# Row maxima of cross-attention from 32-row products in three row tiles

### Which function is being tuned?

```python
def attention(q, k, v):
    scale = 1.0 / jnp.sqrt(jnp.asarray(HD, q.dtype))
    scores = jnp.einsum('bqhd,bkhd->bhqk', q, k) * scale
    probs = jax.nn.softmax(scores, axis=-1)
    return jnp.einsum('bhqk,bkhd->bqhd', probs, v)
q = rms_norm(linear(x, q_w, q_b), norm_q_w).reshape(B, L, NH, HD)
k = rms_norm(linear(ctx_txt, k_w, k_b), norm_k_w).reshape(B, -1, NH, HD)
img_x = attention(q, k_img, v_img)
txt_x = attention(q, k, v)
out = (txt_x + img_x).reshape(B, L, DIM)
```

### Which lines change?

The order of the seven pairs of parts is altered so that rows 0 to 31, 32 to 63 and 64 to 95 of `KS` each hold the first and the second part of the keys. A new tensor `QM` holds the first part of the queries twice in each of these three ranges. It is made by new steps `qm`, of 12 products and one ScalarE copy for each of 8 groups. A maximum product now contracts 32 rows of `QM` and `KS` in place of 112 of `QS` and `KS`, so the maxima are those of q0 x (k0 + k1); successive products use row tile 0, 32 and 64 in turn. Where the `mx` stand between the products of a step is as before; the `qx` steps, which fill `QS`, come later, and `qm` steps are put among them. Two small tensors of the expert gates move into `junk`.

```diff
--- before.py
+++ after.py
@@ -61,10 +61,14 @@
 XSTEP = NPH * KT_TILES
 
 
-PARTS = [(0, 0), (1, 0), (2, 0), (0, 1), (1, 1), (0, 2), (1, 2)]
-QSLOT = [(0, 3), (3, 5), (5, 7)]
+PARTS = [(0, 0), (1, 0), (0, 1), (1, 1), (0, 2), (1, 2), (2, 0)]
+QPAIR = [(0, 2), (2, 4), (4, 6)]
+QLAST = 6
 NPART = len(PARTS)
 KROWS = XD * NPART
+TILE = 2 * XD
+NTILE = 3
+MROWS = TILE * NTILE
 XROWS = KROWS + 2
 MAXN = N_TXT // 3
 MAX_CHUNKS = [(0, MAXN), (MAXN, MAXN), (2 * MAXN, MAXN), (N_TXT, N_IMG)]
@@ -194,10 +198,10 @@
         ev += context.next() + behind.get(i, [])
     while context.after:
         ev += context.next()
-    ev += [("o", 1, 0), ("o", 1, 1), ("v", NSTEP - 1), ("qx", 0, 0), ("qx", 0, 1)]
-    ev += [("o", 1, 2), ("qx", 0, 2), ("qx", 0, 3)] + some(8) + [("o", 1, 3)] + some(4) + [("x1", 1)]
-    ev += some(5) + [("xa", 1)] + some(2) + [("xT", 1)] + some(2) + [("q", 1), ("qsq", 1)]
-    ev += some(len(early)) + [("mred", 0), ("mpost", 0), ("qr", 1), ("wd", 0), ("wd", 1), ("wrd",), ("xb", 0), ("xb", 1)]
+    ev += [("o", 1, 0), ("o", 1, 1), ("v", NSTEP - 1), ("qm", 0, 0), ("qm", 0, 1)]
+    ev += [("o", 1, 2)] + some(7) + [("o", 1, 3)] + some(5) + [("x1", 1)] + some(3) + [("qx", 0, 0), ("qx", 0, 1)]
+    ev += some(3) + [("xa", 1)] + some(3) + [("xT", 1)] + some(3) + [("q", 1), ("qsq", 1)]
+    ev += some(len(early)) + [("mred", 0), ("qm", 0, 2), ("qm", 0, 3), ("mpost", 0), ("qr", 1), ("wd", 0), ("wd", 1), ("wrd",), ("xb", 0), ("xb", 1)]
 
 
     mid = {s: [] for s in range(XSTEP)}
@@ -210,8 +214,9 @@
             (mid if part == 0 else end)[s0 + at].append(e)
         end[s1 - 1] += [("mred", ph)]
         end[s1] += [("mpost", ph)]
-    for at, steps in ((2, [("qx", 1, 0), ("qx", 1, 1)]), (4, [("qx", 1, 2), ("qx", 1, 3)])):
-        end[at] += steps
+    for at, e in ((1, ("qx", 0, 2)), (2, ("qx", 0, 3)), (4, ("qm", 1, 0)), (5, ("qm", 1, 1)), (6, ("qx", 1, 0)), (7, ("qx", 1, 1)),
+                  (11, ("qm", 1, 2)), (12, ("qm", 1, 3)), (14, ("qx", 1, 2)), (15, ("qx", 1, 3))):
+        mid[at].append(e)
     for ph in range(NPH - 1):
         mid[KT_TILES * (ph + 1) + 2] += [("otr", ph)]
     for at, steps in ((30, [("atr", 0)]), (32, [("oproj", 0)]), (33, [("ln3", 0)]), (35, [("cT", 0)])):
@@ -243,8 +248,8 @@
 SCHEDULE = schedule()
 
 
-MISC1 = dict.fromkeys(("ct", "kv", "kt", "xT", "q", "qx", "mx", "mpost"), (6, 7))
-MISC3 = dict.fromkeys(("mx", "mpost", "xT", "q", "qx", "otr", "atr", "oproj", "cT"), (4, 5, 7))
+MISC1 = dict.fromkeys(("ct", "kv", "kt", "xT", "q", "qm", "qx", "mx", "mpost"), (6, 7))
+MISC3 = dict.fromkeys(("mx", "mpost", "xT", "q", "qm", "qx", "otr", "atr", "oproj", "cT"), (4, 5, 7))
 BANKS = [MISC1 | dict.fromkeys(("xt", "ak", "aq", "vt", "v"), (4, 5)) | {"s": (0, 1), "t": (2, 3)},
          MISC1 | {"v": (4,), "o": (5,), "s": (0, 1), "t": (2, 3), "mx": (0, 1, 2, 3)},
          MISC3 | {"st": (0, 2), "gu": (0, 2), "router": (7,), "dn": (4, 5)}]
@@ -314,6 +319,7 @@
         xn = sb("xn", [P, NT, D])
         qraw = sb("qraw", [P, NT, D])
         qres = xn
+        QM = sb("QM", [MROWS, 2, 2, 4, P], BF16)
         qparts = sb("qparts", [P, NT, NH, NPART, XD], BF16)
         sumsq_q = sb("sumsq_q", [P, NT])
         q_rstd = sb("q_rstd", [P, NT])
@@ -385,8 +391,7 @@
             w3p = [sb(f"w3p{k}", [P, 2, 3, FT, F], F32R, stack=sc) for k in range(W_OWN)] + w3p
             logit = sb("logit", [P, NT, E], stack=sc)
             prob = sb("prob", [P, NT, E], stack=sc)
-            beats = sb("beats", [P, NT, E, E], stack=sc)
-            ties = sb("ties", [P, NT, E, E], stack=sc)
+            beats, ties = (junk[:, i * NT * E * E:(i + 1) * NT * E * E].rearrange("p (t i j) -> p t i j", t=NT, i=E) for i in range(2))
             rank = sb("rank", [P, NT, E], stack=sc)
             gate = sb("gate", [P, NT, E], stack=sc)
             top = sb("top", [P, NT], stack=sc)
@@ -693,6 +698,15 @@
                         mm = pe.matmul(dst[0:KROWS, h * P:(h + 1) * P], qparts[:, u, 4 * g + h, :, :].rearrange("p i d -> p (i d)"),
                                        identb[:, :], start=True, stop=True)
                     mm.then_inc(done, 1)
+                elif kind_ == "qm":
+
+                    u, g = arg
+                    pe.wait_ge(q_parts, 3 * u + 1)
+                    for h in range(4):
+                        for r in range(NTILE):
+                            mm = pe.matmul(dst[TILE * r:TILE * (r + 1), h * P:(h + 1) * P], qparts[:, u, 4 * g + h, 0:2, :].rearrange("p i d -> p (i d)"),
+                                           identb[:, :], start=True, stop=True, skip_group_check=True, tile_position=(0, TILE * r))
+                    mm.then_inc(done, 1)
                 elif kind_ == "mx":
 
                     ph, h, c = arg
@@ -700,10 +714,11 @@
                     g = 2 * half + h // 4
                     if (h % 4, c) == (0, 0):
                         pe.wait_ge(ks_loaded[g], 16 * NPART)
-                        wait_read(pe, "qx", qt, g)
+                        wait_read(pe, "qm", qt, g)
                     k0, kn = MAX_CHUNKS[c]
-                    pe.matmul(dst[:, 0:kn], QS[0:KROWS, g, h % 4, qt * P:(qt + 1) * P], KS[half][0:KROWS, h // 4, h % 4, k0:k0 + kn],
-                              start=True, stop=True).then_inc(done, 1)
+                    r = TILE * ((NCHK * h + c) % NTILE)
+                    pe.matmul(dst[:, 0:kn], QM[r:r + TILE, ph % 2, h // 4, h % 4, :], KS[half][r:r + TILE, h // 4, h % 4, k0:k0 + kn],
+                              start=True, stop=True, tile_position=(r, 0)).then_inc(done, 1)
                 elif kind_ == "mpost":
                     pe.wait_ge(mneg_ready, arg[0] + 1)
                     pe.transpose(dst[0:2 * HH, 0:P], mneg[:, :], ident[:, :]).then_inc(done, 1)
@@ -879,10 +894,14 @@
                 elif kind_ == "qr":
 
                     u = arg[0]
-                    for i, (s0, s1) in enumerate(QSLOT):
+                    for i, (src_, dst_) in enumerate(((0, QLAST), (2, 3), (4, 5))):
                         act.wait_ge(q_parts, 3 * u + i + 1)
-                        act.activation(qparts[:, u, :, s0 + 1:s1, :],
-                                       qparts[:, u, :, s0:s0 + 1, :].to_broadcast([P, NH, s1 - s0 - 1, XD]), ACT.Copy).then_inc(q_copied, 1)
+                        act.activation(qparts[:, u, :, dst_, :], qparts[:, u, :, src_, :], ACT.Copy).then_inc(q_copied, 1)
+                elif kind_ == "qm":
+                    u, g = arg
+                    wait_full(act, *e)
+                    act.activation(QM[:, g // 2, g % 2, :, :], src[0:MROWS, :].rearrange("p (h n) -> p h n", h=4),
+                                   ACT.Copy).then_inc(done, 1)
                 elif kind_ == "qx":
                     u, g = arg
                     wait_full(act, *e)
@@ -1072,12 +1091,12 @@
                     if u == 0:
                         dve.wait_ge(kind_rows, 32)
                     dve.wait_ge(q_root, u + 1)
-                    part = [qparts[:, u, :, s0, :] for s0, _ in QSLOT]
+                    part = [qparts[:, u, :, s0, :] for s0, _ in QPAIR]
                     raw = qraw[:, u, :].rearrange("p (h d) -> p h d", d=XD)
                     res = qres[:, u, :].rearrange("p (h d) -> p h d", d=XD)
                     link(dve.scalar_tensor_tensor(out=qraw[:, u, :], in0=qraw[:, u, :], scalar=q_rstd[:, u:u + 1], in1=norm_q[:, :],
                                                   op0=ALU.mult, op1=ALU.mult))
-                    dve.tensor_copy(part[0], raw).then_inc(q_parts, 1)
+                    dve.tensor_copy(qparts[:, u, :, 0:2, :], raw.unsqueeze(2).to_broadcast([P, NH, 2, XD])).then_inc(q_parts, 1)
                     dve.wait_ge(q_parts, 3 * u + 1)
                     link(dve.tensor_tensor(res, raw, part[0], ALU.subtract))
                     dve.tensor_copy(part[1], res).then_inc(q_parts, 1)
```

### What did one profiled run look like?

One profiled execution on the slowest core, in us unless ns is written; L12 is line 12 of the kernel. 1 busy time (PEld: TensorE's weight loads), 2 busy tenths in 40 slices (PEclk: granted clock), 3 DMA queues, 4 the chain that ended last, 5 costly groups with the idle time before them and its releaser, 6 DMA issues.

```text
span 286.4 us, 5632 instructions; the slowest of 8 cores (282.1 to 286.4 us)
## 1 busy us (share of the span) xinstructions
PE 232.6 (81%) x2252; PEld 169.9 (59%) x2252; DVE 154.9 (54%) x368; ACT 134.7 (47%) x266; POOL 65.4 (23%) x89
## 2 busy tenths in 40 slices
PE   1399999996889669762789999999799942999992
PEld 0166665675768457320455566666467621999992
DVE  4132247528862651888559879878811026175543
ACT  0222233376962143640486586585568852342320
POOL 5000230141320220131088342000049064000000
PEclk9999999999999999995599999999989965699999
DMA  6999960000005999999534130160003300000001
GB/s 152 213 277 278 324 144 1 1 0 2 0 2 102 121 120 120 121 126 110 127 104 112 41 74 2 41 184 0 3 4 111 114 0 0 2 0 2 0 2 37
DMA packets 18776, 22.73 MB, mean 79 GB/s; under 512 B 2395, under 2 KB 15388, under 8 KB 18750
## 3 DMA queue, kind: packets, MB, share of 16 engines
q1 hardware_dynamic: 18750, 22.37, 38.6%
HBM read 16.24 MB, written 0.26 MB: 58 GB/s over the span
## 4 chain that ended last, share of the span: by engine, by line
PE 64%; DVE 20%; issue 5%; DMA 4%; ACT 3%; POOL 1%; SPq 1%; DVEq 0%; ACTq 0%
PE psum L555 13%; PE psum L741 9%; PE psum L662 8%; PE psum L723 7%; PE psum L560 6%; PE psum L705 6%; PE psum L642 5%; DVE xmax L1091 4%; DVE copied L1095 4%; DMA ks_made<-in_L_xattn_v_b 3%; PE psum L632 2%; DVE PA L1008 2%; DVE ks_wq L1053 1%; PE psum L622 1%; DVE OT L1014 1%
## 5 line engine op out<-in xcount | busy, mean ns | idle before, releaser
L903 ACT ACTIVATE PX<-psum 128x1024 f32<-128x1024 f32 (+1 forms) x52 | 53.2, 1023 | 26.6 <-PE psum L723 26.0
L1091 DVE TENSOR_REDUCE xmax<-psum 128x1 f32<-128x448 f32 (+1 forms) x104 | 53.3, 556 | 16.4 <-PE psum L705 15.8
L741 PE MATMUL psum<-PX,Vc 128*17 128x128 f32 (+1 forms) x896 | 35.8, 283 | 1.0 <-ACT PX L903 0.6
L1246 POOL TENSOR_TENSOR w3p<-w,w3p 128x512 fp32r<-128x512 f32 x24 | 29.9, 1272 | 10.0 <-ACT w3p L921 9.5
L662 PE MATMUL psum<-ks_made 128*128 128x512 f32 (+2 forms) x56 | 26.5, 632 | 5.3 <-DMA ks_made<-in_L_xattn_v_b 4.8
L555 PE MATMUL psum<-XT,w3p 128*128 128x256 f32 x192 | 26.7, 300 | 1.0 <-issue 1.0
L741 PEld LDWEIGHTS psum<-PX,Vc 128*17 128x17 f32 (+1 forms) x896 | 20.6, 99 | 10.8 <-issue 6.8
L555 PEld LDWEIGHTS psum<-XT,w3p 128*128 128x128 f32 x192 | 25.8, 208 | 1.3 <-issue 1.3
L1241 POOL CAST w3p<-w 128x1536 fp32r<-128x1536 f32 x6 | 8.8, 1472 | 60.7 <-PE psum L723 38.0
L705 PE MATMUL psum<-ks_wq,QS 112*128 112x448 bf16 x64 | 19.8, 355 | 2.9 <-DVE xmax L1091 2.9
L705 PE MATMUL psum<-ks_made,QS 112*128 112x448 bf16 x64 | 18.7, 346 | 2.9 <-DVE xmax L1091 1.8
(11 more groups left out here) (153 smaller groups left out, 359.2 us busy)
## 6 DMA issues: line engine op xcount, KB each, us to landing
ks_made<-kp SPq DMA_DIRECT2D x14, 200.1 KB, 9.9
ks_wq<-kp SPq DMA_DIRECT2D x14, 200.1 KB, 22.0
ks_wq<-in_L_attn_Wq SPq DMA_DIRECT2D x4, 512.0 KB, 10.6
wo<-in_L_attn_Wo SPq DMA_DIRECT2D x1, 2048.0 KB, 13.3
w<-in_L_ffn_Wg SPq DMA_DIRECT2D x8, 256.0 KB, 3.2
w<-in_L_ffn_Wu SPq DMA_DIRECT2D x8, 256.0 KB, 3.9
w<-in_L_ffn_Wd SPq DMA_DIRECT2D x8, 256.0 KB, 5.0
ctxk<-in_ctx SPq DMA_DIRECT2D x1, 768.0 KB, 14.1
```

The costliest lines, as they stand in the source:

```text
L741: mm = pe.matmul(OBv[32 * r:32 * r + VW, v // (MIX + 1), gg * P:(gg + 1) * P], Vc[0:kn, v, HH * half + h, :], PX[0:kn, s % XP_RING, gg, r ...
L903: act.activation(PX[0:kn, s % XP_RING, :, :], psum[0:kn, b:b + 2, :], ACT.Exp, scale=float(XD) ** -0.5).then_inc(done, 1)
L1091: dve.tensor_reduce(xmax[:, ph, h, c:c + 1], src[:, 0:MAX_CHUNKS[c][1]], X_AXIS, ALU.max).then_inc(done, 1)
L1246: ins = pool.tensor_tensor(w3p[ex][:, 1, j, :, :], w3[:, ex % W_RAW, j, :, :], w3p[ex][:, 0, j, :, :].bitcast(F32), ALU.subtract)
```

### How fast was the old version?

| | |
|---|---|
| median of 3 runs | 289.5 us (289.15 to 316.8) |
| profiled execution | 288.25 us |
| its span (slowest core; all cores 282.1 to 286.4) | 286.4 us |
| TensorE matmul busy | 232.6 us (81%) |
| VectorE busy | 154.9 us (54%) |
| ScalarE busy | 134.7 us (47%) |
| GpSimd busy | 65.4 us (23%) |
| share of the chain that ended last | PE 64%, DVE 20%, issue 5%, DMA 4%, ACT 3% |

### What was expected?

TensorE was taken to set the pace in the 36 key-tile steps with maxima, VectorE in phase 0. The terms -3.8 + 1.5 - 0.5 = -2.8 us gave 286.7 us, range 282.5 to 291.5.

### Faster or slower?

Slower: a run takes 5.8% more time than it did.

The changed kernel takes 305.83 us (305.0 to 307.56). The ratio to the kernel before, run on the same chip, is 1.058 with a 95% interval of 1.0524 to 1.0636: 5.8% slower, about 17 us. Of the kernel before, two of the four runs beside it (304.72 and 316.8 us) were in the chip's second, slower state and stay out of the ratio; the other two took 289.15 and 289.5 us. The profiled execution took 305.82 us, its cores' spans are 297.3 to 304.0 us, and their mean granted TensorE clocks 0.869 to 0.889; before they were 0.939 to 0.958.

What follows compares the result with a forecast made beforehand.

Steps and rivals of the forecast that it cites:

- The strongest rival: If row tiles do not overlap or switches cost the saving, additions remain and idle TensorE lowers its clock: 292 us; over 2% slower 0.10.
- The term of 3.8 us kept from the overlap: In 36 steps with maxima, overlapping neighbours in different row tiles save 0.21 us each, 7.6 us at most; half kept.
- the switches: Changes between full-array and row-tiled products, twice more per step, priced by no row, taken to cost half of 7.6 us.
- The term of 1.5 us for the added products and evictions: Eight groups of twelve narrow products and eight ScalarE evictions, six more in the steps, give back about 1.5 us.
- The 0.5 us expected from an earlier start of the maxima: In phase 0 the first maxima need two evictions and some copies fewer ahead: under 1 us, entered as 0.5 us saved.

Runs made afterwards that it cites:

- both 64-row kernels: The changed kernel with 64-row maximum products in one row tile: 308.76 us with data in all rows, 308.81 us with only 32 stationary rows nonzero.

### Why was the prediction wrong?

The prediction said 286.7 us, 1% faster, with a range of 282.5 to 291.5 us; the kernel took 305.83 us, 5.8% slower.

**The main cause, which the sum did not hold: the clock.** The sum priced the products of the steps at the full clock and took it for given that the clock comes back as before. In both kernels TensorE falls to half clock (1.2 GHz) among the maxima of phase 0, where it has gaps, and is still there when the steps begin. With products of 112 rows among the first steps it was back soon after 142 us. With row-tiled ones it stayed at 0.50 until 173 to 180 us on every core, although TensorE was busy for 10.00 of 10 us. Steps 0 to 12 took 38.9 us instead of 25.7 us: 13.2 us of about 17 us. Of the 3.3 us more in steps 12 to 36, about 1.1 us are the added products and 1.4 us the row tiles (both below); the rest is the clock, which on this core was at 0.50 again over their last 1.8 us. That row tiling is the cause is shown by two kernels that differ by one contracted row: with 65 rows, in the full array, 289.99 us; with 64 rows, in a row tile, 308.81 us, and a clock of 1.00 and 0.50 between 150 and 160 us. That the 64-row product is row-tiled shows at full clock: from it to the scores behind it pass 0.30 us, as with tiles of 32 rows, and with 65 rows 0.20 us, as with 112. With 96 rows and everything else of the change in place the kernel took 291.05 us. Zeros in 64 of the 96 rows changed nothing (290.52 us). Using 96 rows only for the maxima in steps 0 to 9 was enough to get the clock back (293.07 us), and row-tiled products in the later steps did not take it away: they hinder its rise, they did not cause a fall in the steps.

The Trainium skill, "TensorE: Matmul & The Clock Gate", Part 1, says that half rate is the default state and "activity releases the throttle". The rows agree for full-array products. With row-tiled ones among them, a TensorE that the profile shows busy without a gap stayed at 0.50 for some 35 us, and there the measurement decides.

**The strongest rival named a lower clock, but by another way and with too small a price.** It expected idle TensorE time to lower the clock, and 292 us. The clock fell in both kernels while TensorE had gaps (busy 3.71 of the 5 us from 125 us before, 4.13 of the 5 us up to the fall after); the difference is that it did not rise again while TensorE was busy throughout.

**The term of 3.8 us kept from the overlap was really a loss.** That neighbours in different row tiles overlap was right: a pair of maximum products lasts 0.36 us instead of 0.56 us. But each border between row-tiled products and the scores costs about 0.10 us (0.55 us instead of 0.45 us from the scores to the maximum product, 0.29 us instead of 0.20 us from it to the scores); at the value products nothing is added. Each step has two borders with the scores, so one with a single product ahead of the value products and a pair behind takes 1.70 us as it did (1.69 us), and one with a single on each side 1.70 us instead of 1.50 us. Steps 12 to 36, on cores at full clock throughout, took 45.7 us in the changed kernel, 47.2 us with all maxima in one row tile, where none can overlap, and 44.3 us with 65 rows in the full array. So the overlap gave 1.5 us there and the borders took 2.9 us: the prediction let the switches eat half of the gain, and they ate about twice the gain. The Trainium skill, "TensorEngine Tiling (Array Packing)", Key Properties, says that changing the tiling mode drains the TensorE; the 0.10 us at each border with the scores agree with it.

**The term of 1.5 us for the added products and evictions was about right.** The same 24 steps took 43.3 us before and 44.4 us with 65 rows and all that was added, 1.1 us more; steps 0 to 12 took 25.7 and 26.5 us. Together that is 1.9 us, and the whole 96-row kernel is 0.6% (0.26 to 0.98%) slower than the one before.

**The 0.5 us expected from an earlier start of the maxima** is not shown. As a mean of the eight cores the first step starts at 137.2 us after and 137.6 us before, which has the size of the term, but single cores lie between 135.5 and 140.3 us, and each mean is of one execution.

What stays open: whether the row-tiled products themselves or the borders to the scores keep the clock from rising; no kernel had row-tiled products without borders. Also open is what released it near 180 us. In the changed kernel and in both 64-row kernels, all 24 cores came back within 5 us of the start of the 32 value products of the key tile of both kinds. With the few full-array and `qm` products next to them these are the longest run without a maximum product in the steps up to there. Six of eight cores with all maxima in one tile of 32 rows did the same. The other two ran the same products and stayed at half, one until 222.1 us, at the next such tile, the other until 247.8 us, behind four products of the output projection and eight scores. So these products alone are no sufficient explanation.

### What carries over to other kernels?

Where a kernel comes out of a pause at half clock, look at what its first microseconds on TensorE are made of, and keep them in the full array until the granted clock is back: 64-row tiled products in place of 65-row full ones cost 18.8 us here. Row tiles pay only in runs long enough to cover the borders: a pair saves 0.2 us, and the two borders with the scores that every step has cost 0.2 us. A sum made of durations read at one clock needs a line that asks whether the change leaves that clock alone.

### What did the runs show of the hardware?

- The granted clock stayed at 0.50 for 35 us and more with TensorE busy 10.00 of 10 us on a mix of full and row-tiled products, and it did not fall from 1.00 under the same products (1.00 from 180 to 220 us).
- The release can differ by core for the same program: with 32-row products in one tile in the kernel before, core 7 was at 1.00 from 157 us and ended at 294.7 us, core 5 of the same die stayed at 0.50 until 257 us and ended at 333.9 us.
- A contraction of 32 rows lasts as long as one of 112: 0.36 us for 448 columns at full clock in both. Two in different row tiles last 0.36 us together.
- Going from full-array to row-tiled products or back cost about 0.10 us at the scores (0.55 us against 0.45 us, 0.29 us against 0.20 us) and nothing at the value products (0.29 us in both).
- A product of 64 rows that names no tile behaves as row-tiled (0.30 us to the scores, clock at 0.50), one of 65 rows does not (0.20 us, 1.00).
- Zeros in 64 of the 96 rows of the stationary operand did not bear on the clock: 290.52 us, and 291.05 us with data in all.
